# Output projection inside the second expert layer, with its operands read during the last head pair

### What does this kernel compute?

```python
x = x + 0.5 * ffn(layernorm(x))
x = x + attention(layernorm(x))
x = x + 0.5 * ffn(layernorm(x))
out = x

def attention(x):            # 16 heads of 64, relative positions
    ...
    out = einsum('bhij,bhjd->bhid', softmax(scores), V)
    out = out.transpose(0, 2, 1, 3).reshape(b, n, e)
    return einsum('bne,fe->bnf', out, Wo) + bo

def ffn(x):                  # groups of 32 tokens, 128 experts
    logits = einsum('bgtd,des->bgtes', grouped, controller) + tie
    perm = (logits == max over the 32 tokens)
    dispatched = einsum('bgtd,bgtes->bgesd', grouped, perm)
    inner = relu(einsum('bgesd,desf->bgesf', dispatched, f1) + bias)
    intermediate = einsum('bgesf,esfd->bgesd', inner, f2)
    return einsum('bgesd,bgtes->bgtd', intermediate, perm)
```

### Which lines change?

The end of `emit_attn` is cut off and becomes the head of the second `emit_ffn`. Operands are loaded by ScalarE's queue, in pieces of 256 KB, while items 3 to 15 of the last pair are computed; the last pair's results go straight into their place in SBUF and not through `aofm`. In the second expert layer each tile is projected, added, stored to `xs2` and normalized from where it lies. Its transposes come after the next tile's projection, and logits are taken for two tiles at a time (`G = 2`). The first four blocks of expert weights are loaded when all of that is done. The first expert layer keeps its order, with `G = 4`.

```diff
+            def prefetch(i):
+                if i == 0:
+                    wt("scalar", ("pe", b.cnt["pe"]), ("ve", b.cnt["ve"]),
+                       *ao_tok)
+                if i < 28:
+                    m, part = i // 4, i % 4
+                    dma("scalar", ap(AOF + 2048 * m + 512 * part, [[1, 512]]),
+                        AP(aofm.tensor, 128 * m * S + 512 * part,
+                           [[S, 128], [1, 512]]), "af")
+                elif i < 44:
+                    m, part = (i - 28) // 2, i % 2
+                    dma("scalar", ap(WO[m] + 512 * part, [[1, 512]]),
+                        AP(wot.tensor, 128 * m * DM + 512 * part,
+                           [[DM, 128], [1, 512]]), "wo")
...
+                    if n > LAST + 2:
+                        prefetch(4 * (n - LAST - 3) + c)
...
+                    dst = AOT + 512 * slot + 128 * (q % 4)
+                    if n >= LAST:
+                        dst = AOF + 2048 * p + 128 * q
...
-            wt("sync", ("pe", b.cnt["pe"]), ("ac", b.cnt["ac"]),
-               ("ve", b.cnt["ve"]), ao_tok[0], ao_tok[1], *qs_free)
-            for m in range(8):
-                wo_ld = dma("sync", ap(WO + 1024 * m, [[1, 1024]]),
-                            wot[128 * m:128 * (m + 1), :], "sx")
...
-            for m in range(8):
-                aof_ld = dma("sync", ap(AOF + 2048 * m, [[1, 2048]]),
-                             aofm[128 * m:128 * (m + 1), :], "lxa")
...
+                def after(t):
+                    if t % 2 == 0 and t >= 2:
+                        emit_logits(t // 2 - 1)
+                    if t < NT:
+                        emit_tr(t)
+                    if t % 2 == 1 and t >= 3:
+                        emit_pt(t // 2 - 1)
+
+                for t in range(NT):
+                    k = next_pair()
+                    wt("tensor", pair_free[k])
+                    for nb in range(2):
+                        for m in range(8):
+                            tok = mm(PS[:, 1024 * k + 512 * nb:
+                                        1024 * k + 512 * (nb + 1)],
+                                     ap(AOF + 2048 * m + 128 * t, [[1, 128]]),
+                                     ap(WO[m] + 512 * nb, [[1, 512]]),
+                                     m == 0, m == 7, sig=(nb == 1 and m == 7))
+                    xo = ap(XT[t % 2], [[1, 1024]])
+                    wt("vector", tok, x_ld[t], bo_ld)
+                    y = do("vector", lambda e, xo=xo, k=k: e.tensor_tensor(
+                        xo, PS[:, 1024 * k:1024 * (k + 1)], xo, ALU.add))
+                    pair_free[k] = y
+                    wt("vector", y)
+                    y = do("vector", lambda e, xo=xo: e.tensor_tensor(
+                        xo, xo, ap(BO, [[1, 1024]]), ALU.add))
+                    wt("sync", y)
+                    st_tok[t] = dma("sync", dst_hbm[128 * t:128 * (t + 1), :],
+                                    xo, ("so", "sp")[t % 2])
+                    h_t[t] = emit_ln_tile(t, XT[t % 2], H + 1024 * t, y, ())
+                    if t + 2 < NT:
+                        wt("sync", st_tok[t], h_t[t])
+                        x_ld.append(dma(
+                            "sync", xo, src_hbm[128 * (t + 2):128 * (t + 3), :],
+                            ("xta", "xtb")[t % 2]))
+                    if t >= 1:
+                        after(t - 1)
+                after(NT - 1)
+                after(NT)
+                emit_pt(NT // 2 - 1)
...
+            if attn is not None:
+                wt("sync", ("pe", b.cnt["pe"]), *st_tok[NT - 2:])
+                for c in range(4):
+                    load_weights(c)
```

More of the change, by code:

```diff
@@ L99, in build_nc @@
                     "aow", "aox", "yxa", "yxb", "yxc", "yxd",
-                    "ysa", "ysb", "ysc", "ysd", "lxa", "lxb", "lxc", "lxd",
+                    "ysa", "ysb", "ysc", "ysd", "lxa", "lxb", "lxc", "lxd", "wo", "af",
                     "rga", "rgb", "rgc", "rgd", "rha", "rhb", "rhc", "rhd",
@@ L191, in emit_ln_tile, with emit_ffn @@
                 h_ap, x_ap, st(MEAN), st(RSTD), ALU.subtract, ALU.mult))
-        def emit_ffn(src_hbm):
+        def emit_ffn(src_hbm, attn=None, dst_hbm=None):
             PT, PRM, LG, BDM, BD, RM = 0, 2048, 4096, 4096, 4608, 4864
-            D, H = XA, HBASE
             W1 = [TAIL + 2048 * i for i in range(4)]
@@ L198, in emit_ffn @@
             ITS = (5120, TAIL + 8192, TAIL + 10240)
-            CT, HFM = 5120, TAIL + 8192
             FB, MASK = TAIL + 12288, TAIL + 12320
@@ L202, in emit_ffn @@
                                                STT + 48, STT + 64, STT + 80)
+            if attn is None:
+                D, H, G = XA, HBASE, 4
+                CT, HFM = 5120, TAIL + 8192
+            else:
+                D, H, G = HBASE, XA, 2
+                CT, HFM, BO = TAIL + 10240, TAIL + 8192, TAIL + 11264
+                XT = (TAIL, TAIL + 1024)
             for eng in Bld.ENGS:
                 barrier(eng)
[L207 to L216, removed]
             WSEM = ("fba", "fbb", "fbc", "fbd")
@@ L231, in load_weights @@
                               f2r[128 * c:128 * (c + 1), :], WSEM[k])
-            for c in range(4):
-                load_weights(c)
+            x_ld = []
+            if attn is None:
+                ct_ld = dma("sync", ap(CT, [[1, 1024]]), ctrlc[:, :], "ld")
+                LXS = ("lxa", "lxb", "lxc", "lxd")
+                for ch in range(4):
+                    x_ld.append(dma(
+                        "sync", ap(D + 4096 * ch, [[DM, 4], [1, DM]]),
+                        AP(src_hbm.tensor, src_hbm.offset + 512 * DM * ch,
+                           [[DM, 128], [128 * DM, 4], [1, DM]]), LXS[ch]))
+            else:
+                for t in range(2):
+                    x_ld.append(dma("sync", ap(XT[t], [[1, 1024]]),
+                                    src_hbm[128 * t:128 * (t + 1), :],
+                                    ("xta", "xtb")[t]))
+                bo_ld = dma("sync", ap(BO, [[1, 1024]]), borep[:, :], "sx")
+                ct_ld = dma("sync", ap(CT, [[1, 1024]]), ctrlc[:, :], "ld")
+            dma("sync", ap(FB, [[1, 32]]), f1bs[:, :], "ld")
+            mk_ld = dma("sync", ap(MASK, [[1, 128]]), maskh[:, :], "ld")
+            if attn is None:
+                for c in range(4):
+                    load_weights(c)
+            else:
+                ct_ld = mk_ld
             npair, pair_free = [0], [None, None, None]
@@ new lines, in emit_tr @@
+            def emit_tr(t):
+                k = next_pair()
+                wt("tensor", h_t[t], pair_free[k])
+                for m in range(8):
+                    tok = mm(PS[:, 1024 * k + 128 * m:
+                                1024 * k + 128 * (m + 1)],
+                             ap(H + 1024 * t + 128 * m, [[1, 128]]),
+                             IDENT[:, :], True, True, sig=(m == 7), tr=True)
+                dst = ap(HFM + 128 * (t % G), [[128 * G, 8], [1, 128]])
+                src = PS[:, 1024 * k:1024 * (k + 1)]
+                before = lg_t.get(t // G - 1)
+                if t % 4 == 3:
+                    wt("vector", tok, before)
+                    hfm_t[t] = do("vector", lambda e: e.tensor_copy(dst, src))
+                else:
+                    wt("scalar", tok, before)
+                    hfm_t[t] = do("scalar", lambda e: e.activation(
+                        dst, src, AF.Copy, scale=1.0))
+                pair_free[k] = hfm_t[t]
@@ L319, in emit_logits @@
             def emit_logits(ch):
                 k = next_single()
-                wt("tensor", ct_ld, *sing_free[k], hfm_t[4 * ch + 2],
-                   hfm_t[4 * ch + 3])
-                bank = 3072 + 512 * k
+                wt("tensor", ct_ld, *sing_free[k],
+                   *(hfm_t[t] for t in range(G * ch, G * ch + G)))
+                bank, w = 3072 + 512 * k, 128 * G
                 for m in range(8):
-                    lg_t[ch] = mm(PS[:, bank:bank + 512],
+                    lg_t[ch] = mm(PS[:, bank:bank + w],
@@ L326, in emit_logits @@
                                   ap(CT + 128 * m, [[1, 128]]),
-                                  ap(HFM + 512 * m, [[1, 512]]),
+                                  ap(HFM + w * m, [[1, w]]),
                                   m == 0, m == 7, sig=(m == 7))
@@ L330, in emit_logits @@
                 v = do("vector", lambda e: e.tensor_tensor(
-                    ap(LG, [[1, 512]]), PS[:, bank:bank + 512],
-                    AP(TIE4[:, :].tensor, 0, [[128, 128], [0, 4], [1, 128]]),
+                    ap(LG, [[1, w]]), PS[:, bank:bank + w],
+                    AP(TIE4[:, :].tensor, 0, [[128, 128], [0, G], [1, 128]]),
                     ALU.add))
@@ L336, in emit_logits @@
                 v = do("vector", lambda e: e.reduce_max(
-                    ap(RM, [[1, 16]]), ap(LG, [[32, 16], [1, 32]]), axis=AX.X))
+                    ap(RM, [[1, 4 * G]]), ap(LG, [[32, 4 * G], [1, 32]]),
```

(101 more changed lines are left out.)

### What did one profiled run look like?

One profiled execution on the slowest core, in us unless ns is written; L12 is line 12 of the kernel. 1 busy time (PEld: TensorE's weight loads), 2 busy tenths in 40 slices (PEclk: granted clock), 3 DMA queues, 4 the chain that ended last, 5 costly groups with the idle time before them and its releaser, 6 DMA issues.

```text
span 4013.7 us, 80428 instructions; the slowest of 8 cores (3958.7 to 4013.7 us)
## 1 busy us (share of the span) xinstructions
PE 3488.2 (87%) x29600; PEld 2195.3 (55%) x29600; DVE 2088.0 (52%) x2643; ACT 1553.5 (39%) x1985; POOL 190.3 (5%) x293
## 2 busy tenths in 40 slices
PE   6988469999999999999999999999988679688942
PEld 4776134565565566566566556557555434367710
DVE  4333223666666666666666666666677401344311
ACT  3222122544544554554454454554455300133300
POOL 0000000000000000000000000000000000000001
PEclk8799777999999999999999999999999789899965
DMA  4567883664564564465465466455467241426597
GB/s 133 168 190 252 304 248 112 201 198 143 188 211 147 179 215 158 166 211 178 160 206 189 156 199 195 148 194 193 144 205 230 90 151 74 173 80 257 208 323 265
DMA packets 247231, 746.71 MB, mean 186 GB/s; under 512 B 16336, under 2 KB 66000, under 8 KB 237648
## 3 DMA queue, kind: packets, MB, share of 16 engines
q1 hardware_dynamic: 182864, 422.79, 31.8%
q0 software_dynamic: 64000, 318.79, 23.9%
HBM read 414.49 MB, written 327.02 MB: 185 GB/s over the span
## 4 chain that ended last, share of the span: by engine, by line
PE 74%; DMA 12%; ACT 4%; issue 4%; DVE 4%; SPq 1%; POOL 0%; DVEq 0%; ACTq 0%; POOLq 0%
PE PS L158 64%; PE PS L155 10%; DMA out<-SCR 3%; DMA xs<-SCR 3%; ACT SCR L913 3%; DMA SCR<-f2r 3%; DVE SCR L820 1%; DVE SCR L910 1%; DMA SCR<-xs 1%; ACT SCR L851 1%; DMA SCR<-aofm 1%; DMA SCR<-x 1%; SPq L56 1%; DVE SCR L830 0%; DMA SCR<-itb 0%
## 5 line engine op out<-in xcount | busy, mean ns | idle before, releaser
L158 PE MATMUL PS<-SCR 128*64 128x128 f32 (+6 forms) x20864 | 3144.4, 392 | 319.7 <-DMA SCR<-itb 95.7
L158 PEld LDWEIGHTS PS<-SCR 128*64 128x64 f32 (+3 forms) x20864 | 1773.6, 166 | 1222.6 <-issue 1172.7
L820 DVE TENSOR_TENSOR SCR<-PS,SCR 128x1024 f32<-128x1024 f32 (+3 forms) x608 | 642.4, 1057 | 743.0 <-PE PS L158 731.9
L155 PEld LDWEIGHTS PS<-IDENT,SCR 64*128 64x128 f32 (+1 forms) x8736 | 455.1, 140 | 572.4 <-issue 549.8
L155 PE MATMUL PS<-IDENT,SCR 64*128 64x64 f32 (+1 forms) x8736 | 555.0, 235 | 184.2 <-DVE SCR L287 63.3
L830 DVE TENSOR_REDUCE SCR<-SCR 128x2 f32<-128x1024 f32 x512 | 622.8, 1216 | 26.7
L851 ACT ACTIVATE SCR<-SCR 128x2048 f32<-128x2048 f32 x256 | 510.6, 1996 | 123.0 <-DVE SCR L844 122.7
L734 ACT ACTIVATE SCR<-PS 128x1024 f32<-128x1024 f32 (+2 forms) x448 | 413.9, 924 | 234.2 <-PE PS L158 217.8
L913 ACT ACTIVATE SCR<-PS 128x1024 f32<-128x1024 f32 x256 | 262.4, 1025 | 362.7 <-PE PS L155 347.7
L910 DVE COPY SCR<-PS 128x1024 f32<-128x1024 f32 x256 | 311.4, 1216 | 21.3 <-PE PS L155 19.7
L875 ACT ACTIVATE SCR<-PS 128x128 f32<-128x128 f32 x128 | 35.5, 278 | 529.1 <-PE PS L155 523.4
(11 more groups left out here) (47 smaller groups left out, 601.7 us busy)
## 6 DMA issues: line engine op xcount, KB each, us to landing
qsl<-SCR SPq DMA_DIRECT2D x320, 512.0 KB, 4.8
itb<-SCR POOLq DMA_DIRECT2D x64, 1024.0 KB, 11.9
SCR<-itb SPq DMA_DIRECT2D x32, 2048.0 KB, 25.9
SCR<-f1p SPq DMA_DIRECT2D x64, 512.0 KB, 9.6
SCR<-f2r SPq DMA_DIRECT2D x64, 512.0 KB, 12.7
SCR<-qsl POOLq DMA_DIRECT2D x16, 2048.0 KB, 10.3
SCR<-qsl POOLq DMA_DIRECT2D x16, 1920.0 KB, 10.5
SCR<-qsl POOLq DMA_DIRECT2D x16, 1792.0 KB, 10.0
```

The costliest lines, as they stand in the source:

```text
L155: return do("tensor", lambda e: e.matmul(out, lhsT, rhs, start=start, stop=stop, is_transpose=True), sig)
L158: return do("tensor", lambda e: e.matmul(out, lhsT, rhs, start=start, stop=stop), sig)
L820: e.tensor_tensor(sr(n, a0, [[1, w]]), pap(BK_C + a0 - j0, [[512, 2], [1, w]]), in1, ALU.add))
```

### How fast was the old version?

| what | value |
| --- | --- |
| time, median of 3 runs | 4011.73 us (4002.98 to 4015.97) |
| the profiled execution: own time | 4015.4 us |
| the profiled execution: span of the slowest core | 4013.7 us |
| spans of the 8 cores | 3958.7 to 4013.7 us |
| TensorE (PE) busy | 3488.2 us, 87% of the span |
| VectorE (DVE) busy | 2088.0 us, 52% |
| ScalarE (ACT) busy | 1553.5 us, 39% |
| DMA over the span | 186 GB/s, 746.71 MB |
| PE on the chain that ended last | 74% |

### What happened to the run time?

Run time went down by 1.2%.

The change made the kernel faster: the ratio of its time to the time before, on the same chip, is 0.9884, with a 95% interval of 0.9855 to 0.9912. Against 4012 us that is 46.5 us less, between 35 and 58. The ratio leaves out executions in which one die ran at a lower clock, two of the five that were taken, so the plain median of 4063.55 us is no figure to compare, and the undisturbed times were 3957 to 3969 us.

The account below looks back on a forecast made before the run. The prediction took TensorE to set the end, broken by two stretches with nothing to read. From 4011.7 us it took 81 (44.9 and 36) and added 15 for the early reads: 3946 us, range 3922 to 3972.

Parts of the forecast that it names:

- The wait for the operands: Last attention result to output projection: the 44.9 us while weights and attention output load should go almost wholly.
- The stretch between projection and dispatch: Projection's end to first dispatch: of 86 us, 50 remain (transposes 14, logits 28, last tile 8) and 36 go.
- The price of the early reads: Last head pair: 44 transfers issued by ScalarE, some 22 us of issuing, delayed evictions and later score reads; 15 us charged.
- The way to the other side: Last 13 items: prefetch delays each by 7 us, 91 us against 81 saved, so 4022 us; chance of slower 0.02.
- The sum: Whole kernel: 4011.7 us less 81 saved plus 15 charged, about 3946 us.

### Why was the prediction right, and where a term was off?

The main cause of the outcome is that two stretches in which TensorE stood idle went almost wholly or in part. With its operands already in SBUF the projection started 22.2 us after the last softmax instead of 63.3 (mean of the 8 cores), and with the layernorm, transposes and logits placed between projection tiles the first dispatch came 274.6 us after the first projection matmul instead of 307.6. That is 74.1 us. Against it the last head pair became 21.5 us longer, in its items 115 to 127 (items are counted through all 8 pairs, 16 in each; the operands are read from item 115 on). Run alone, each half gave its own part: with the operands read only after the last item, the stretch from projection to dispatch still took 274.5 us, and the ratio was 0.9904; with the early reads but separate stages the projection started after 19.3 us, and the ratio was 0.9913.

The 21.5 us are late band reads. Each item adds a band of position scores, which is written to HBM two items ahead and read back one item ahead, and VectorE can't add before that read has landed. As a mean of the 8 cores VectorE idled 22.3 us for these reads between items 115 and 127, against 1.0 us before the change.

Point by point:

- The wait for the operands. The prediction let all 44.9 us between the last attention result and the projection go, read off the slowest core. Right: about 2 us stayed there, and the mean over the cores fell by 41.1 us.
- The stretch between projection and dispatch. It let 36 us go of 86, and kept 14 of transposes, 28 of logits and 8 for the last tile. Right in kind and size: 33.0 us measured. The 50 us that it left standing beside the projection's 222.9 were 51.7. On the slowest core 17.9 us of these passed behind the end of the projection, with the last tiles' transposes and logits in them.
- The price of the early reads. This is the term that was mis-sized: 15 us charged, 21.5 measured. No sum stood behind the 15, so that it came as near is in part luck. It was also argued from a wrong part of the machine. The prediction gave ScalarE 22 us of issuing, as an estimate, and TensorE's waits for its evictions as the first reason, and late reads as the second. The issues took 15.6 us of the stretch and cost at most about one: with all 44 transfers in place but their rows cut to 128 bytes, items 115 to 127 took 213.0 us against 211.8 in the kernel before. The rest of the price is late band reads. With the same 44 transfers kept out of items 116 to 122, most of whose reads have little room, it came down from 21.5 to 7.1 us.
- The way to the other side. The prediction feared 7 us in each of the last 13 items, 91 us in all, by late reads and late evictions. The late reads were real and cost some 6 us in an item, but only four to six items on a core had one.
- The sum. It was 66 us, for 3946 us; the stages that the change touches give 52.6 (74.1 - 21.5), and the ratio gives 46.5, with 35 to 58 as its interval, so some 3965 us, toward the upper end of the stated 3922 to 3972. Both errors went the same way: the reads cost 6.5 us more, and the saved stretches were 7 us smaller as means over the cores than as read off the slowest one. The rest lies outside the change: the stretch up to item 115 alone differs by 4.7 us between the two profiled executions.

What could have been seen in the trace of before: in the middle items of the last pair, a band read landed just before it was needed. Worked out on the slowest core from the landing of each read and the start of the first addition behind it, the room was 0.5, 0.3 and 0.8 us in items 118 to 120, and 8 to 11 us in items 124 to 127. The prediction looked at shares of busy time over 50 us, which do not show this. The room decides who pays: the average lengthening of a band read was only 1.8 us (9.6 to 11.4 us from issue to landing, mean of the 8 cores) and that of a score write before it 2.0 us (6.4 to 8.4), but the two stand one behind the other, so 3.8 us met less than 1 us of room. Single reads were later than that: the largest wait on core 1 was 5.6 us.

The clock is part of that price. From item 115 to 127 TensorE stood at 1.2 GHz for 8.5 us before the change and for 31.7 us after it, by the clock records of the trace (mean of the 8 cores), and its idle time in gaps over 0.1 us rose from 36.8 to 52.5 us. The added idle time is 15.7 of the 21.5 us; the rest fits work done at half the clock, which was argued from these figures and not tried by itself.

Two side points stayed open. The stretch from the first dispatch to the end was 471.0 us against 469.1; it lay between 468.2 and 472.5 in all the kernels, so it is not laid to the change. And why larger pieces help stays open, beyond that the issues cost about nothing: with the same bytes in 15 transfers, in one execution, items 115 to 127 took 221.3 us, and the packets of their queue took 1.0% of the engines' span instead of 1.3%. The smaller packets alone, after the last item, took 0.9%, so the 1.3% was not their size by itself. Whether it is the DMA engines or the memory behind them that slows a packet beside other traffic, no run separates.

### What carries over to other kernels?

Before reading something ahead in a stage that is "not bound by DMA", look for the transfers of that stage that are needed at once, and measure their room from landing to first use, item by item, and put the reads where that room is large; here that brought the price from 21.5 to 7.1 us. Issuing them from an engine with idle time was cheap here (about 1 us for 44 issues); what cost was that their bytes lengthened the transfers beside them. Larger rows are worth a trial (12 us less here), though why they helped was not shown. And where a store, a reload and a normalization stand between two matmul stages, taking the second stage tile by tile behind the first removes all of it but TensorE's own work and the last tile's share: here 52 of 85 us stayed, of which some 42 were TensorE's own work.

### What did the runs show of the hardware?

- Transfers from one queue lengthen those of another. Operands on ScalarE's queue made writes on the sync queue and reads on GpSimd's queue land 2.0 and 1.8 us later, while the flow over items 115 to 120 rose only from 233 to 245 GB/s and the DMA share from 0.74 to 0.89 (means of the 8 cores). The Trainium skill ("DMA: Bandwidth & Descriptors", section "Issuing engines are not separate DMA queues") says that transfers of all issuing engines run on the same 16 DMA engines and interleave, and that a further issuing engine saves only issue time. The runs agree with the first; none of them issues the same transfers from another engine, so they say nothing on the second.
- How long a packet takes depends on the traffic beside it. The same 6336 packets, 11.54 MB, took 0.9% of the engines' span when read after the last item and 1.3% during the last pair.
- A transfer of 256 KB (128 rows of 2 KB) from `aofm` took 7.7 us from issue to landing in the last pair, as long as one of 1 MB (128 rows of 8 KB) from the same tensor at the same places.
- A wait of some 5.5 us in the midst of dense matmuls was paid again in part: TensorE's clock stood at 1.2 GHz for 6.8 us around its end, eight matmuls of 512 columns behind it took 3.76 us instead of 1.99, and an item with such a wait was some 6 us longer.
